# A graph network's attention layers: score logits in PSUM, and one-hot blocks by four wide comparisons instead of 49 small ones

**Trace summary.** How to read it: one execution, slowest core, us unless ns; L and a number is a source line. 1 busy time by engine, 2 the same in 40 slices (tenths; PEclk the granted TensorE clock), 3 DMA queues, 4 the chain that set the end, 5 groups by cost and what they waited for, 6 DMA issues and landing times.

```text
span 7120.8 us, 96786 instructions
## 1 busy us (share of the span) xinstructions
PE 5377.1 (76%) x33473; PEld 4161.9 (58%) x33473; DVE 5001.0 (70%) x15778; ACT 2117.4 (30%) x3520; POOL 3334.2 (47%) x3274
## 2 busy tenths in 40 slices
PE   6999979898898887377676777765277777767773
PEld 5999968787786664245454554543155555554552
DVE  7999964785882335577767777766477777777776
ACT  3555544544474443111111111112111111111111
POOL 1222100000000001777777777774777777777773
PEclk9999999999999998688888888887688888888886
DMA  4323267676889960345454544542354544545553
GB/s 146 136 118 136 122 242 255 229 261 213 289 271 215 224 143 26 83 124 126 111 124 111 126 120 117 125 118 52 78 126 112 126 124 115 125 110 126 125 122 87
DMA packets 1103555, 1021.75 MB, mean 143 GB/s; under 512 B 467063, under 2 KB 957709, under 8 KB 1098870
## 3 DMA queue, kind: packets, MB, share of 16 engines
q1 hardware_dynamic: 998150, 790.99, 38.5%
q0 software_dynamic: 104976, 225.47, 13.4%
HBM read 569.77 MB, written 346.75 MB: 129 GB/s over the span
## 4 chain that ended last, share of the span: by engine, by line
POOL 43%; issue 14%; PE 3%; DVE 3%; DMA 0%; ACT 0%; SPq 0%; POOLq 0%; DVEq 0%; ACTq 0%
POOL arena L831 41%; POOL arena L839 2%; PE PS L1310 1%; POOL segment_terms L812 1%; PE PS L1306 0%; PE PS L1447 0%; POOL arena L817 0%; PE PS L1289 0%; PE PS L1388 0%; DVE arena L2146 0%; DVE arena L2147 0%; DVE arena L2242 0%; DVE arena L2241 0%; DVE arena L2233 0%; PE PS L1282 0%
## 5 line engine op out<-in xcount | busy, mean ns | idle before, releaser
L831 POOL DMA_INDIRECT arena<-table,arena x2944 | 2893.7, 983 | 897.0 <-issue 897.0
L1178 PE MATMUL PS<-count_pieces,node_halves 128*128 128x512 f32 (+1 forms) x4704 | 1085.5, 388 | 70.8 <-DVE count_pieces L1781 36.4
L1034 ACT ACTIVATE arena<-PS 128x396 f32<-128x396 f32 (+1 forms) x1078 | 527.4, 491 | 2038.9 <-PE PS L1388 2031.2
L2043 DVE TENSOR_SCALAR arena<-shift 128x128 bf16<-128x128 bf16 x9408 | 1065.4, 220 | 3.3
L1401 PE MATMUL PS<-X,arena 128*128 128x396 bf16 x5952 | 1037.3, 331 | 0.0
L1178 PEld LDWEIGHTS PS<-count_pieces,node_halves 128*128 128x128 f32 x4704 | 858.3, 189 | 242.0 <-issue 37.3
L1388 PE MATMUL PS<-arena 128*128 128x132 f32 x6272 | 952.1, 318 | 2.6 <-DVE arena L2030 2.6
L1366 PE MATMUL PS<-ident,arena 128*32 128x128 f32 x392 | 101.3, 412 | 1123.6 <-DMA arena<-table,arena 1123.6
L1388 PEld LDWEIGHTS PS<-arena 128*128 128x128 f32 x6272 | 916.0, 226 | 46.3 <-issue 2.8
L1117 PE MATMUL PS<-arena 128*128 128x49 bf16 x7936 | 804.8, 278 | 24.1 <-DVE arena L1619 21.7
L1401 PEld LDWEIGHTS PS<-X,arena 128*128 128x128 bf16 x5952 | 569.8, 97 | 418.3 <-issue 3.2
(11 more groups left out here) (372 smaller groups left out, 4932.8 us busy)
## 6 DMA issues: line engine op xcount, KB each, us to landing
arena<-counts SPq DMA_DIRECT2D x315, 896.0 KB, 4.8
segment_sums<-arena SPq DMA_DIRECT2D x96, 2176.0 KB, 10.8
counts<-arena SPq DMA_DIRECT2D x31, 3136.0 KB, 9.4
arena<-table,arena POOLq DMA_INDIRECT x2944
vec<-edge_rows SPq DMA_DIRECT2D x192, 64.0 KB
arena<-counts SPq DMA_DIRECT2D x21, 448.0 KB, 3.3
table<-arena SPq DMA_DIRECT2D x2, 3332.0 KB, 14.1
arena<-table SPq DMA_DIRECT2D x2, 3332.0 KB, 15.0
```

The costliest lines, as they stand in the source:

```text
L831: g_.indirect_dma_start(out=ring[n % RING][:, i, :], out_offset=None, in_=table_d[j][:, :], in_offset=bass.IndirectOffsetOnAxis(ap=other[: ...
L1034: c_.activation(out_rows[:, g:g + width, 0:SW], PS[:, 4 + m % 2, 0:width * SW].rearrange("p (t f) -> p t f", f=SW), ACT.Copy)\
L1178: last = t_.matmul(PS[:, 2 + g % 2, 0:w].rearrange("p (u r) -> p u r", r=CK), X2[:, blk, t, :], PC[:, n % 3, 0:units(g), b, :], start=(blk ...
L2043: last = v_.tensor_scalar(spots[t][:, b, :], block_at[:, t, :], float(b + 1), None, ALU.is_equal)
```

**Timings so far.**

- median of three runs: 7096.43 us (7095.65 to 7097.07)
- the profiled execution, its own time: 7122.59 us
- its span in the profile: 7120.8 us
- busy: PE, DVE, POOL, ACT: 76%, 70%, 47%, 30%
- gathers of attention (line 831): 2944, first start 2893.9, last start 6930.8 us of the span
- PE clock granted, mean of the attention loops: 0.85

**Reference program.**

```python
xw = (x @ W).reshape(n, H, FH)
e = leaky_relu(al_s[src] + al_d[dst], 0.2)
m = segment_max(e, dst, num_segments=n)
ee = exp(e - m[dst])
den = segment_sum(ee, dst, num_segments=n)
out = segment_sum(ee / den[dst] * xw[src], dst, num_segments=n)
```

**Change tried.**

`spot` makes its 49 blocks by four `tensor_tensor` comparisons, of 13, 13, 13 and 10 blocks (`WIDE = 13`). The one operand is `block_at` in SBUF, read again for each block; the other is the list of numbers 1 to 49 in fp32, which is written to PSUM bank 3 once per layer, each number read 128 times. In `score`, `logit` and `seg_upto` move to PSUM (bank 0, partitions 32 to 63 and 64 to 95); the buffer of the sum before the slope stays in SBUF as `raw`. No instruction is moved past another, and no wait is added or taken away.

```diff
+    WIDE = 13
...
-        logit, seg_upto, seg_max, weight = (AR(33544 + 512 * t, 512)[0:BT] for t in range(4))
+        raw, seg_max, weight = (AR(33544 + 512 * t, 512)[0:BT] for t in (0, 2, 3))
...
+        logit, seg_upto = (PS[BT * t:BT * t + BT, 0, :] for t in (1, 2))
...
                 link(v_.tensor_copy(seg_upto.rearrange("t (h e) -> t h e", h=H), b))
-                link(v_.tensor_tensor_scan(logit, starts, seg_upto, FAR, ALU.add, ALU.max))
+                link(v_.tensor_tensor_scan(raw, starts, seg_upto, FAR, ALU.add, ALU.max))
                 dve.wait_ge(s["scores_turned"], n + 1)
-                link(v_.tensor_tensor(logit, logit, PS[0:BT, 0, :], ALU.add))
+                link(v_.tensor_tensor(raw, raw, PS[0:BT, 0, :], ALU.add))
                 dve.sem_inc(s["scores_taken"])
-                link(v_.scalar_tensor_tensor(logit, logit, SLOPE, logit, ALU.mult, ALU.max))
+                link(v_.scalar_tensor_tensor(logit, raw, SLOPE, raw, ALU.mult, ALU.max))
                 link(v_.tensor_tensor_scan(seg_upto, starts, logit, FAR, ALU.add, ALU.max))
                 need(dve, "tops_turned", n)
                 link(v_.tensor_tensor_scan(seg_max[:, ::-1], ends[:, ::-1], seg_upto[:, ::-1], FAR, ALU.add, ALU.max))
...
-                for b in range(NB):
-                    last = v_.tensor_scalar(spots[t][:, b, :], block_at[:, t, :], float(b + 1), None, ALU.is_equal)
+                for lo in range(0, NB, WIDE):
+                    hi = min(lo + WIDE, NB)
+                    last = v_.tensor_tensor(spots[t][:, lo:hi, :], block_at[:, t, :].unsqueeze(1).broadcast_to([P, hi - lo, P]),
+                                            PS[:, 3, P + lo:P + hi].unsqueeze(2).broadcast_to([P, hi - lo, P]), ALU.is_equal)
                 last.then_inc(s["pick_hot"], 1)
...
                 link(v_.tensor_copy(PS[:, 3, 0:P], iota_row[:, :]))
+                link(v_.tensor_copy(PS[:, 3, P:P + NB], iota_row[:, 1:NB + 1]))
```

**Outcome.** New time over old: 0.9903, so faster.

The changed kernel takes 7027.99 us in the median of six runs (7025.86 to 7031.45), the kernel before 7096.04 beside it (six runs): ratio 0.9903, 95% interval 0.9893 to 0.9914. That is 68 us, clear of noise and of the sign that was forecast; 7004 was predicted, 7028 came, inside the range of 6975 to 7040.

The account below looks back on a forecast made before the run. POOL's back-to-back gathers, held by DVE instructions, were taken to bound the attention loops. 14.6 + 20.3 + 49.9 + 17.0 = 101.8 us won, 9.4 lost, 92.4 net, taken from the median 7096.4: 7004 us, range 6975 to 7040.

Parts of the forecast that it names:

- scans and copy 66.9 us: Score chain with operands in PSUM: gathers no longer held, 49.9 us won behind scans and 17.0 behind the copy.
- comparisons 34.9: Wide comparisons with one operand in PSUM: 14.6 us of held gathers and 20.3 of starved ones won on POOL.
- The slope was put at 18.1: Slope of line 2010 still reads two SBUF tensors: with gathers freely placed it costs 18.1 us, 9.4 more than before.
- the 20.3 of starved gathers: Four gathers kept out by a whole run of small comparisons and the copy: 20.3 us to win.
- From the profile to the median: The 92.4 us give 7030.2 from the profiled 7122.6, or 7004.0 from the runs' median of 7096.4, 26 us shorter.
- Comparisons at 7.1 us per tile: Four wide comparisons on DVE take 7.1 us per tile in place of 5.46: +1.7 per tile, +3.4 per batch.
- DVE's margin of about 5 us per tile: DVE's longer work costs time only from about +5 us per tile, where busy time and ring of waits pass 37.5.
- The ring through SP's list: Waits from segment sums through SP's edge list, DVE and PE back to segment sums: 32.5 us before, 34.1 after, under 37.5.
- Rival (a): Only copy and comparisons stop holding POOL, scans hold it whatever their operands: 51.9 us won, 7044; 7 in 100.
- Rival (b): DVE becomes the bound: wide comparisons take 13.6 us per tile, +500 us, near 7600; 3 in 100.
- (c): Nothing happens: long gathers only coincide with DVE's work, their cause is elsewhere; 7096; 3 in 100.
- (d): More: slope and line 2039 meet no early point, 113 us won, 6983; or unprofiled runs starve more often; 7 in 100.

Follow-up runs that it names:

- run 3: Changed kernel with the 49 small comparisons per tile kept, so only the score chain moves to PSUM: 7027.93 us, ratio 0.9907 to the kernel before.
- run 4: Changed kernel with the slope made of two instructions, each reading at most one SBUF tensor: 7007.49 us, ratio 0.9877 to the kernel before.
- run 7: Changed kernel with the block numbers read from SBUF in place of PSUM: 7457.28 us, ratio 1.0539 to the kernel before.
- run 2: Kernel before with the wide comparisons alone, score chain left in SBUF: 7087.32 us, ratio 0.9988 to the kernel before.
- run 11: Changed kernel with the slope in two instructions, timed again on another chip: 7014.39 us, ratio 0.9876 to the kernel before.
- run 12: Changed kernel with the slope in two instructions and 49 small comparisons per tile, on the last chip: 7033.07 us, ratio 0.9899 to the kernel before.
- run 5: Changed kernel with the first comparison of each tile made twice: 7057.35 us, ratio 0.9973 to the kernel before.
- run 6: Changed kernel with all four comparisons of each tile made twice: 8088.89 us, ratio 1.1432 to the kernel before.
- run 1: Kernel before, unedited, timed and profiled again: median 7095.05 us, ratio 0.9998, profiled execution 7106.2 us.
- run 8: Changed kernel with the slope in two instructions and 49 small comparisons per tile, on an earlier chip: 7009.95 us, ratio 0.9905 to the kernel before.

**Why the prediction came out as it did.**

**POOL bounds the loops, and DVE instructions hold its gathers**: right. Runs 3, 4 and 7 show it by taking the holding operand away from the score chain, from the slope, and putting one into the comparisons. In the loops POOL waited for nobody before or after.

**What was won per kind**: scans and copy 66.9 us and comparisons 34.9 were named, and in the changed kernel the holds of all of them are gone. The slope was put at 18.1 and measured 15.8. The gathers' mean was forecast at 952 ns and is 949. The loops shrank by 98.3 us against the profile that the sum was made against, where 92.4 net were forecast. But the sum by parts is not borne out where parts were tried alone: the score chain alone won 68 us (run 3), which is all that was won, and the comparisons' term of 34.9 us won 9 alone (run 2) and nothing that the medians show beside the new score chain. Of this term 12.2 us stood under the comparisons in run 3 and went, 6.4 came back at the slope, and for the 20.3 of starved gathers nothing was left to win: the profile of run 3 has none, though it has the small comparisons. Only with the slope split as well do wide comparisons win 18.7 us (runs 11 and 12). The parts overlap. That the slope came so near its forecast is in part luck: the prediction took the gathers to be freely placed, and run 2 shows that a hold places those behind it.

**From the profile to the median**: this step failed, though the time stayed inside the range. The 92.4 us were taken from the median, 7096.4, as if the distance of 26 us to the first profile were fixed. It wasn't: in two more profiles the loops of the kernel before last 4022.5 and 4020.4 us, 15 less, 10 of it by two starved gathers fewer. Against these the loops win 83 us. The rest of the way to the medians' 68 and 79 us isn't settled. The end of the program is no part of it: after the last gather it lasts 189.0, 190.9 and 189.9 us in the three profiles of the kernel before and 190.6 and 190.2 in the two of the changed one. Its beginning differs: the changed kernel's first gather starts at 2899.5 and 2902.1 us, the kernel before's at 2893.9, 2890.1 and 2890.9, that is 6 to 12 us later, in a part of the program that the change doesn't touch. Run 4 and the runs 5 to 7, on another chip, hold the wide comparisons and the new score chain too and start at 2881.6 to 2891.9, which speaks against the change as the cause; it stays open. The term of the sum that was mis-sized is that of the starved gathers, 20.3 us from four events in one execution; two more executions of the same kernel had 10.0 and 10.6.

**Comparisons at 7.1 us per tile**: 6.88 in the timeline, +1.4 and not +1.7, since they follow each other closely; DVE's busy time grew by 294 us (300 forecast).

**The score chain's durations stay**: right but for the copy, +0.47 us, for which POOL never waits. `score` still waits for PE, but 31 us in 4 turns (line 2010) in place of 176 in 81 (line 2008 before).

**DVE's margin of about 5 us per tile**: wrong, though it didn't matter here. The ring through SP's list was followed, but not DVE's own turn with its wait for PE's picks. Runs 5 and 6 place the edge near 3.1 us per tile, of which the change uses 1.4; past it the cost first comes at the end of a layer, by falling behind. The end of a layer isn't late in the changed kernel, as forecast.

**Rivals.** Rival (a) fell with run 3. The Trainium skill, "SBUF — State Buffer", section "Who interferes with whom", infers that a two-input operation leaves descriptor generation alone; for these gathers that can't be relied on, as comparisons with two SBUF tensors stretched them from 0.94 to 1.5 us (run 7). The inference itself isn't refuted: a gather also reads its index column from SBUF, and for such a read the same section expects a two-input operation to be in the way, as the prediction quotes it. No run here parts the reading from the writing. Rival (b) needs 3.1 us per tile and would cost far more than was worked out for it (47.9 us per batch at 8.5 us per tile over the kernel before, run 6); (c) is refuted by run 7; what (d) assumed, a slope that holds nothing, is run 4 and not the change.

**What to carry to other kernels.**

When GpSimd issues gathers back to back and bounds a loop, look at what each long gather ends after: DVE instructions with two SBUF tensors, and copies or scalar operations from SBUF to SBUF, are the ones to change, and an operand in PSUM does it even where DVE itself gets slower, as long as DVE's turn, its waits for others included, stays under GpSimd's. Price holds as a whole, by the loop's time and not by adding the share of each kind, since a held gather decides which instruction the next one meets. An instruction that held nothing may just have been missed. Before a profile's rare events go into a sum, look at a second profile.

**What the runs showed of the hardware beyond what was expected.**

- A gather seems to be held at two points. A DVE instruction with two SBUF tensors holds it early: it then ends 0.82 us after the slope and 0.76 us after a scan, and one that starts less than 0.1 us before the slope ends goes free. Behind a run of small comparisons, or the SBUF copy, it can also end 0.12 us after (runs 1 and 12), so there it is held near its end too. What it does at these two points isn't shown.
- A series of 49 small comparisons with about 0.1 us between starts kept a waiting gather out for all of its 5.1 us, though gathers in the same series mostly take their turn: 4, 2 and 2 times in the profiles of the kernel before, 3 in run 12, never in runs 3 and 8, of some 98 batches each.
- The copy of 32x512 fp32, which reads its source with a stride of 4, takes 0.60 us from SBUF to SBUF and 1.07 into PSUM; a scan, 1.21 us in SBUF, 1.21 reading one operand from PSUM, 1.23 also writing there.
